# A four-layer kernel on one core: partial sums of the last stage in a new order, the residual sums of the first stage on GpSimd, and a new beginning of the first stage

## The chip, the cores and the metric

The kernel runs on one core of one Trainium2 chip. The time is that of the device in microseconds (us). Of the kernel before there are three runs with a time and one profiled execution. TensorE multiplies matrices (PE in the rows; its weight loads, PEld, run beside it), VectorE (DVE), ScalarE (ACT) and GpSimd (POOL) work element by element, and SyncE (SP) issues the transfers between the memory off the chip and the on-chip memory (SBUF). Matmul results land in PSUM banks. Each engine runs its own instructions in order and waits for the others by semaphores.

## The reference

The input is 8 sequences of 512 tokens of 512 floats. Four layers follow each other, each as `x = x + layernorm(layer(layernorm(x)))`:

```python
# 1: delta attention, 6 heads of 64: causal convolution of q, k, v, then a recurrence over the tokens
S = S * exp(g_t); u = b_t * (v_t - k_t @ S); S = S + outer(k_t, u); o_t = (q_t * scale) @ S
out = (rms(o) * o_norm_w * silu(gate)) @ Wo.T
# 2: y = rms_norm(relu(x @ W1)**2) @ W2, with ternary weights
# 3: causal attention with rotary positions, 16 heads of 32
# 4: the last stage: weights of 4 bits, one scale for each group of 128 inputs
gate_up = einsum('bsh,oh->bso', x, w_gu)      # 512 -> 2 * 1408
h = silu(gate) * up
y = einsum('bsi,hi->bsh', h, w_down)          # 1408 -> 512
y = y / rms(y)
```

## The kernel before

The layers run one behind the other, each over all 8 sequences, one sequence ("trip") after another. A tile is 128 partitions by the free size, so a sequence is 4 token tiles (TT = 4) and the 512 channels are 4 chunks (KC = 4). Every engine's program is written out by hand; its order is the order of the code, and there is no scheduler. A first trip, a last trip and a hardware loop over the trips between are built from one function `trip` for each engine.

**First stage (names `da_`).** A preparation block loads the weights `w_delta` in four chunks, scales them (`wf`, L420), and cuts each into a float16 high part (ScalarE, L412) and a low part (VectorE, L430); the same for `w_o` (L424, L414, L432). An engine goes on only when all engines have ended the block. Then `begin` of each engine treats sequence 0: layernorm of `x_in` (`front`: L173 to L188, a power on GpSimd L213, `normalise` L200), transposes (L223), cuts (L230, L235), the gates' matmuls (L575 to L577), nine projections with three convolution taps each on VectorE (L1190), the norms, the decay, the layernorm of sequence 1, and then, for each of the four chunks of 128 tokens, `differences` (PE L627, L628), their exponentials (ACT L942), products of keys and queries (PE L635), the matrices `NL` and `AT` (DVE L1228), and the turned and scaled values and keys `vn`, `kd` (L1249, L1253).

`trip(i)` then inverts the triangular blocks of sequence i (from `spread_rows`, L667, on), projects sequence i + 1 meanwhile, and ends with a loop over the four chunks c, which I call the chunk loop: state products (PE L735), right side (DVE L1294, `rhs` L1298), `solve` (PE L746, L749), solution copy (ACT), new state and output. In that loop VectorE also does, at c = 0, the residual sums of the sequence before (`post_add`, L285, four adds), and, at c = 1, the normalisation of sequence i + 2 (L200, four instructions). GpSimd squares the output of each chunk (`squares`, L1074) and prepares `decay_rows` (L1067). The buffer that the sums read (`post.tmp`) is the one that the normalisation writes (`ln.xln`).

**Last stage (names `fp_`).** A sequence goes through JC = 11 blocks of 128 hidden units. For each block j TensorE computes eight partial sums (4 chunks k of the input, gate and up for each), into a ring of four PSUM banks (`part`), because each has its own scale for a hidden unit. ScalarE copies the first gate and the first up sum with their scales into `g_acc` and `u_acc` (L2586), VectorE folds the other six in (L2649), in the order gate, up, gate, up. ScalarE computes `silu` (L2597), VectorE `h` (L2689), ScalarE its high half (L2605), GpSimd its low half (L2629), and TensorE multiplies block j - 1 by `w_down` (12 matmuls, L2526 to L2528). Between the folds VectorE does the norms of the sequence before and the sequence after. In the first sequence the 4-bit weights are decoded between the blocks: VectorE L2472, L2491, L2481, ScalarE L2464, L2461, GpSimd `w_lo` L2449.

```python
def fold(i, j, k, kind):                      # L2642, before
    n, acc = j * NPART + 2 * k + kind, (g_acc, u_acc)[kind]
    dve.wait_ge(ev["part_ready"].sem, ev["part_ready"].upto(i, n + 1))
```

## Time and profile before

| what | value |
|---|---|
| runs with a time | 3571.44, 3574.03, 3580.65 us, median 3574.03 us |
| profiled execution | 3581.15 us |
| its span, first to last instruction | 3579.3 us |
| mean granted TensorE clock | 0.914 of full speed |
| first load of `x_in` issued by SyncE | 2.35 us |
| busy share of the span | PE 85%, VectorE 69%, ScalarE 34%, GpSimd 25% |
| last stage | from 2888 us on: the first sequence to 3011 us, the next six about 78.4 us each, the last to the end |

A busy share is a mean over stages with different limits; what bounds a stretch is seen in the order of its instructions and in what ended each wait. A row of the timeline reads: start, duration, engine, line, operation, what is written and read, shape, count of instructions merged, and in square brackets the idle time of the engine before and what ended it.

### The profile page before, as it was taken

What the parts mean: (1) busy time and instruction counts of PE and PEld (TensorE: products, weight loads), DVE (VectorE), ACT (ScalarE), POOL (GpSimd) and SP (SyncE); (2) the same over time, 40 slices, a digit from 0 to 9 for tenths busy, and PEclk for the clock granted to TensorE, in tenths of its full rate; (3) what the DMA queues carried; (4) which work ended last, traced back from release to release, by engine and by line L of the source; (5) the groups of instructions that cost most, each with busy time, mean ns of one, the idle gap of its engine ahead of it and who ended that gap; (6) DMA issues with size and microseconds to landing.
All of it is one profiled execution on the core that took longest, in us unless ns stands there. A gap on an engine that the chain in (4) does not pass through costs nothing. (4 is left out here: it accounts for less than half of the span.)

```text
span 3579.3 us, 71842 instructions
## 1 busy us (share of the span) xinstructions
PE 3039.2 (85%) x27904; PEld 1699.8 (47%) x27904; DVE 2468.0 (69%) x4655; ACT 1231.2 (34%) x2278; POOL 890.5 (25%) x694
## 2 busy tenths in 40 slices
PE   4799999999998835999997888888888758999997
PEld 2577667677676722444443444444444313333332
DVE  4554755657556248888787667666766668899887
ACT  3133232342332124333332343334333424333343
POOL 0111311112113013777774111111111012111111
PEclk9799898999899557999999999999999879999999
DMA  2000100101000024000000000000000031000000
GB/s 88 13 13 3 37 25 15 37 2 37 25 2 25 25 82 165 1 0 0 0 0 22 1 2 2 2 2 1 2 2 1 1 82 33 12 12 23 12 12 24
DMA packets 37858, 75.38 MB, mean 21 GB/s; under 512 B 3896, under 2 KB 5944, under 8 KB 37560
## 3 DMA queue, kind: packets, MB, share of 16 engines
q1 hardware_dynamic: 37560, 71.20, 5.9%
q8 instruction: 213, 3.49, 0.4%
q14 instruction: 85, 0.70, 0.1%
HBM read 54.41 MB, written 16.78 MB: 20 GB/s over the span
## 5 line engine op out<-in xcount | busy, mean ns | idle before, releaser
L2543 PE MATMUL fp_part<-io_xT_hi,fp_w_gu 128*128 128x512 f16 x704 | 274.6, 390 | 75.0 <-ACT fp_g_acc L2586 38.6
L2544 PE MATMUL fp_part<-io_xT_lo,fp_w_gu 128*128 128x512 f16 x704 | 272.4, 387 | 0.0
L2129 ACT ACTIVATE ra_prob<-ra_t 128x512 f32<-128x512 f32 (+3 forms) x512 | 196.7, 438 | 164.8 <-PE ra_t L2008 160.9
L2239 DVE TENSOR_REDUCE ra_mx<-ra_s 128x1 f32<-128x128 f32 x448 | 194.1, 475 | 82.8 <-PE ra_s L1983 79.2
L1190 DVE SCALAR_TENSOR_TENSOR da_acc<-da_b,da_taps,da_acc 128x511 f32<-128x511 f32 (+2 forms) x216 | 160.3, 744 | 118.5 <-ACT da_acc L909 112.8
L2649 DVE SCALAR_TENSOR_TENSOR fp_g_acc<-fp_part,fp_gu_scl,fp_g_acc 128x512 f32<-128x512 f32 x264 | 195.6, 741 | 54.5 <-ACT fp_g_acc L2586 37.3
L2629 POOL TENSOR_TENSOR fp_h_lo<-fp_h,fp_h_hi 128x512 f16<-128x512 f32 x88 | 101.9, 1158 | 521.2 <-ACT fp_h_hi L2605 521.2
L1629 PE MATMUL tf_y<-tf_w,tf_h_hi 128*128 128x512 bf16 x512 | 195.5, 382 | 32.8 <-DVE tf_h_lo L1752 32.6
L1650 PE MATMUL tf_z<-io_xT_hi,tf_w 128*128 128x512 f16 x512 | 195.2, 381 | 9.9 <-PEq L1487 9.9
L1705 POOL TENSOR_TENSOR tf_sq<-tf_h 128x512 f32<-128x512 f32 x120 | 178.6, 1488 | 85.8 <-DVE tf_h L1747 84.6
L2649 DVE SCALAR_TENSOR_TENSOR fp_u_acc<-fp_part,fp_gu_scl,fp_u_acc 128x512 f32<-128x512 f32 x264 | 195.2, 739 | 0.0
L1651 PE MATMUL tf_z<-io_xT_lo,tf_w 128*128 128x512 f16 x512 | 195.0, 381 | 0.0
L1630 PE MATMUL tf_y<-tf_w,tf_h_lo 128*128 128x512 bf16 x512 | 194.9, 381 | 0.0
L2543 PEld LDWEIGHTS fp_part<-io_xT_hi,fp_w_gu 128*128 128x128 f16 x704 | 68.8, 98 | 246.2 <-ACT fp_g_acc L2586 58.8
L1676 ACT ACTIVATE tf_relu<-tf_z 128x512 f32<-128x512 f32 x128 | 76.4, 597 | 303.2 <-PE tf_z L1651 289.3
L1710 POOL TENSOR_TENSOR tf_total<-tf_total,tf_sq 128x512 f32<-128x512 f32 x120 | 169.3, 1411 | 9.4
L2597 ACT ACTIVATE fp_silu<-fp_g_acc 128x512 f32<-128x512 f32 x88 | 55.5, 630 | 333.9 <-DVE fp_g_acc L2649 333.9
L1747 DVE TENSOR_TENSOR tf_h<-tf_relu 128x512 f32<-128x512 f32 x128 | 132.3, 1034 | 52.2 <-ACT tf_relu L1676 48.3
L2023 PE MATMUL ra_at<-ra_prob,ra_val 128*32 128x512 f32 (+3 forms) x1024 | 162.5, 462 | 0.0
L2026 PE MATMUL ra_den<-ra_prob,ra_tally 128*32 128x512 f32 (+3 forms) x1024 | 162.5, 462 | 0.0
L1980 PE MATMUL ra_s<-ra_kT,ra_qT 64*128 64x128 f16 x448 | 77.1, 340 | 94.2 <-DVE ra_mx L2239 88.6
L1936 PE MATMUL ra_t<-rw_w_hi,io_xT_hi 128*128 128x512 f16 x384 | 146.4, 381 | 11.4 <-PEq L134 11.1
(373 smaller groups left out, 8063.7 us busy)
## 6 DMA issues: line engine op xcount, KB each, us to landing
fp_words<-fp_words SPq DMA_DIRECT2D x33, 256.0 KB
da_x_in<-x SPq DMA_DIRECT2D x8, 1024.0 KB, 5.6
da_x_res<-x SPq DMA_DIRECT2D x8, 1024.0 KB, 5.5
mixed<-da_x_res SPq DMA_DIRECT2D x8, 1024.0 KB, 4.3
io_x<-mixed SPq DMA_DIRECT2D x8, 1024.0 KB, 13.3
out<-io_x SPq DMA_DIRECT2D x8, 1024.0 KB, 4.3
tq_stage<-W_fc_T SPq DMA_DIRECT2D x16, 256.0 KB, 5.2
tq_stage<-W_proj_T SPq DMA_DIRECT2D x16, 256.0 KB, 2.7
```

Source lines behind the costliest of these rows:

```text
L1629: pe.matmul(y_ps[t][:, :], hh[:, n % 2, tok], w2[:, n, :], start=(n == 0), stop=False)
L1630: mm = pe.matmul(y_ps[t][:, :], hl[:, n % 2, tok], w2[:, n, :], start=False, stop=(n == HC0 - 1))
L1650: pe.matmul(z_ps[n % 2][:, :], w1[:, k, hid], ln.hi[:, k, :], start=(k == 0), stop=False)
L1651: mm = pe.matmul(z_ps[n % 2][:, :], w1[:, k, hid], ln.lo[:, k, :], start=False, stop=(k == KC - 1))
L1705: pool.tensor_tensor(total[:, :] if n == 0 else sq[:, :], h[:, n % 2, :], h[:, n % 2, :], ALU.mult).then_inc(ev["sq_ready"].sem, 1)
L1710: pool.tensor_tensor(total[:, :], total[:, :], sq[:, :], ALU.add).then_inc(ev["total_ready"].sem, 1)
L2023: pe.matmul(at_ps[a_ * HD:(a_ + 1) * HD, k * P:T], val[:, k, 2 * j + e, :], wedge(j, e, k), start=(k == 0), stop=(k == TT - 1))
L2129: act.activation(wedge(j, e, k), t_ps[step(j, k, e) % RING][:, k * P:T], ACT.Exp, scale=SCORE_SCALE).then_inc(ev["exp_done"].sem, 1)
L2239: dve.reduce_max(mx[:, j % 2, t, e:e + 1], banks[e][:, 0:(t + 1) * P], AX).then_inc(ev["mx_ready"].sem, 1)
L2543: pe.matmul(out[:, :], codes, ln.hi[:, k, :], start=True, stop=False)
L2544: pe.matmul(out[:, :], codes, ln.lo[:, k, :], start=False, stop=True).then_inc(ev["part_ready"].sem, 1)
L2649: dve.scalar_tensor_tensor(out=acc[:, j % 2, :], in0=part_ps[n % RINGS][:, :], scalar=gu_scl[:, n:n + 1], in1=acc[:, j % 2, :], op0=ALU.mu ...
```

## The change

Three parts. In the last stage the order of a block's partial sums becomes gate 0, gate 1, up 0, up 1, gate 2, gate 3, up 2, up 3. ScalarE copies three of them (gate 0, up 0 into `u_acc`, up 1 into `u_more`), GpSimd adds `u_more` to `u_acc`, VectorE folds five. ScalarE's copies of the up sums of block j + 1 now stand behind the high half of block j. VectorE takes a pending norm step after the first fold, one after the third and the rest behind `h`.

In the first stage's chunk loop GpSimd does the four residual sums at c = 0, ahead of `squares`; the normalisation of sequence i + 2 is spread, tiles 0 and 1 at c = 1, tile 2 at c = 2, tile 3 at c = 3.

At the beginning the layernorm, the transposes and the cuts of sequence 0 move into the preparation block; the weights are cut from the staged values with the scale in the instruction, without `wf`; the large transfers are issued ahead of the small ones. In `begin` the layernorm of sequence 1 moves in between the convolutions, `differences` of a chunk waits for the exponentials of the chunk before instead of its values and keys, and values and keys are turned in two other banks.

```diff
+            @block.tensor
+            def _(pe):
+                ln.turned.open(pe)
+                ln.transposes(pe, 0)
             @block.scalar
-                act.wait_ge(consts_in, 16 * len(small))
+                ln.hi_cut.open(act)
+                act.wait_ge(a_in, 16)
                 act.activation(neg_a[:, :], a_log[:, :], ACT.Exp).then_inc(a_ready, 1)
                 for k in range(KC):
-                    act.wait_ge(wf_ready, k + 1)
-                    act.activation(w_hi[:, k, :], wf[:, k, :], ACT.Copy).then_inc(hi_ready, 1)
+                    act.wait_ge(w_in[k], 16)
+                    act.activation(w_hi[:, k, :], stage[:, k, :], ACT.Copy, scale=WS).then_inc(hi_ready, 1)
+                    if k == 0:
+                        ln.cut_hi(act, 0)
...
             @block.vector
-                for k in range(KC):
-                    dve.wait_ge(w_in[k], 16)
-                    dve.tensor_scalar(wf[:, k, :], stage[:, k, :], WS, None, ALU.mult).then_inc(wf_ready, 1)
+                dve.wait_ge(x_loaded, 16)
+                ln.normalise(dve, 0)
...
-            def differences(i, c):
+            def differences(i, c, apart=False):
                 wait(pe, ev["rg_ready"], i, c + 1)
-                if c >= 1:
+                if c >= 1 and apart:
+                    wait(pe, ev["e_ready"], i, 2 * c)
+                elif c >= 1:
                     wait(pe, ev["vn_ready"], i, c)
                     wait(pe, ev["kd_ready"], i, c)
...
             def trip(i, par, first, last, ahead):
                 nxt, prv = at(i, 1), at(i, -1)
+                if first:
+                    wait(pe, ev["vn_ready"], i)
...
+            def post_add(i):
+                pool.wait_ge(res_loaded, 16 * (i + 1) if isinstance(i, int) else i[0] * 16 + 16 * (i[1] + 1))
+                for t in range(TT):
+                    wait(pool, post.y_read, i, t + 1)
+                    pool.tensor_tensor(x_res[:, t, :], x_res[:, t, :], post.tmp[:, t, :], ALU.add).then_inc(post.x_done.sem, 1)
...
                     if not last and c + 1 < TT:
                         decay_rows(nxt, c + 1)
+                    if not first and c == 0:
+                        post_add(prv)
                     squares(i, c)
...
-                    if not first and c == 0:
-                        post_add(prv)
-                    if ahead and c == 1:
-                        normalise(at(i, 2))
+                    if ahead:
+                        for t in ((), (0, 1), (2,), (3,))[c]:
+                            if t == 0 and not first:
+                                wait(dve, post.x_done, prv)
+                            ln.apply(dve, at(i, 2), t)
...
+        ORDER = ((0, 0), (0, 1), (1, 0), (1, 1), (0, 2), (0, 3), (1, 2), (1, 3))
...
+                    pool.wait_ge(ev["started"].sem, ev["started"].upto(i, 3 * (j + 1)))
+                    pool.tensor_tensor(u_acc[:, j % 2, :], u_acc[:, j % 2, :], u_more[:, j % 2, :], ALU.add).then_inc(ev["summed"].sem, 1)
                     pool.wait_ge(ev["hi_ready"].sem, ev["hi_ready"].upto(i, j + 1))
...
-                    for k in range(1, KC):
-                        for kind in range(2):
-                            fold(i, j, k, kind)
-                        if k < KC - 1 and between:
-                            between.pop(0)()
-                    while between:
+                    fold(i, j, 1, "started", 3 * j + 1)
+                    if between:
                         between.pop(0)()
+                    fold(i, j, 4, "folded", 5 * j + 1)
+                    fold(i, j, 5, "folded", 5 * j + 2)
+                    if between:
+                        between.pop(0)()
+                    fold(i, j, 6, "summed", j + 1)
+                    fold(i, j, 7, "folded", 5 * j + 4)
```

On ScalarE, in the first sequence of the last stage, one block stands in the program before like this:

```order
L2586 ACTIVATE fp_g_acc<-fp_part,fp_gu_scl 128x512
L2586 ACTIVATE fp_u_acc<-fp_part,fp_gu_scl 128x512
L2605 ACTIVATE fp_h_hi<-fp_h 128x512
L2597 ACTIVATE fp_silu<-fp_g_acc 128x512
L2464 ACTIVATE fp_w_gu<-fp_bits 128x512 x2
L2461 ACTIVATE fp_w_hi<-fp_val 128x512
```

In the changed program the same engine and block read:

```order
L2611 ACTIVATE fp_g_acc<-fp_part,fp_gu_scl 128x512
L2642 ACTIVATE fp_h_hi<-fp_h 128x512
L2611 ACTIVATE fp_u_acc<-fp_part,fp_gu_scl 128x512
L2611 ACTIVATE fp_u_more<-fp_part,fp_gu_scl 128x512
L2634 ACTIVATE fp_silu<-fp_g_acc 128x512
L2489 ACTIVATE fp_w_gu<-fp_bits 128x512 x2
L2486 ACTIVATE fp_w_hi<-fp_val 128x512
```

The copy of the up sum has moved behind the high half, and a second one stands behind it.

On GpSimd, in a trip of the first stage (`rg` is the decay rows, `nk` the key norms, `sq` the squares of a chunk's output), the program before has:

```order
L1067 TENSOR_TENSOR da_rg<-da_mats,da_g 128x768
L1094 TENSOR_TENSOR da_nk<-da_norms,da_root 128x24
L1067 TENSOR_TENSOR da_rg<-da_mats,da_g 128x768
L1074 TENSOR_TENSOR da_sq<-da_o 128x384
L1067 TENSOR_TENSOR da_rg<-da_mats,da_g 128x768
L1074 TENSOR_TENSOR da_sq<-da_o 128x384
```

The changed program has, at the same place:

```order
L1087 TENSOR_TENSOR da_rg<-da_mats,da_g 128x768
L1120 TENSOR_TENSOR da_nk<-da_norms,da_root 128x24
L1087 TENSOR_TENSOR da_rg<-da_mats,da_g 128x768
L1116 TENSOR_TENSOR da_x_res<-da_x_res,da_ln_x 128x512 x4
L1094 TENSOR_TENSOR da_sq<-da_o 128x384
L1087 TENSOR_TENSOR da_rg<-da_mats,da_g 128x768
L1094 TENSOR_TENSOR da_sq<-da_o 128x384
```

The four residual sums have come in between the decay rows of chunk 1 and the squares of chunk 0.

On VectorE the preparation block before reads:

```order
L420 TENSOR_SCALAR dq_wf<-dq_stage 128x1548 x4
L424 TENSOR_SCALAR dq_wf_o<-dq_stage_o,dq_o_w 128x1536
L425 CAST da_future<-dq_future 128x128
L427 TENSOR_SCALAR da_neg_a<-da_neg_a 128x6
L430 TENSOR_TENSOR da_w_lo<-dq_wf,da_w_hi 128x1548 x4
L432 TENSOR_TENSOR da_wo_lo<-dq_wf_o,da_wo_hi 128x1536
```

The changed block on VectorE begins with the layernorm (its last three instructions, the product, the cast and the cut of `w_o`, are left out here):

```order
L173 BN_STATS da_ln_stats<-da_x_in 128x6 x4
L180 COPY da_ln_counts<-da_ln_stats 128x4
L182 BN_AGGR da_ln_mv<-da_ln_stats 128x2 x4
L188 TENSOR_SCALAR da_ln_ve<-da_ln_mv 128x4
L200 TENSOR_SCALAR da_ln_x<-da_x_in,da_ln_mv,da_ln_rs 128x512 x4
L437 TENSOR_SCALAR da_neg_a<-da_neg_a 128x6
L440 SCALAR_TENSOR_TENSOR da_w_lo<-dq_stage,da_w_hi 128x1548
L235 TENSOR_TENSOR da_xT_lo<-da_recur,da_xT_hi 128x512
L235 TENSOR_TENSOR da_xT_lo<-da_b,da_xT_hi 128x512 x3
L440 SCALAR_TENSOR_TENSOR da_w_lo<-dq_stage,da_w_hi 128x1548 x3
```

The four scalings (L420) are gone, and the layernorm and the cuts of sequence 0 have moved ahead of most of the weights.

## Rows read from the trace of the kernel before

**Rows 1.** Timeline of the first 45 us: VectorE, ScalarE and TensorE.
```profile
14.86 1.49 ACT L412 ACTIVATE da_w_hi<-dq_wf 128x1548 f16<-128x1548 f32 x1 [3.97 <-DVE dq_wf L420]
...
29.31 1.75 DVE L432 TENSOR_TENSOR da_wo_lo<-dq_wf_o,da_wo_hi 128x1536 f16<-128x1536 f32 x1
...
33.35 2.41 DVE L173 BATCH_NORM_STATS2 da_ln_stats<-da_x_in 128x6 f32<-128x512 f32 x4
...
37.67 1.92 DVE L200 TENSOR_SCALAR da_ln_x<-da_x_in,da_ln_mv,da_ln_rs 128x512 f32<-128x512 f32 x4 [1.22 <-POOL da_ln_rs L213]
...
44.69 0.34 PE L575 MATMUL da_b<-da_w_hi,da_xT_hi 128*128 128x396 f16 x1 [1.42 <-DVE da_xT_lo L235]
```

**Rows 2.** Page, transfers: what, times issued, size, median us to landing.
```profile
da_x_in<-x SPq DMA_DIRECT2D x8, 1024.0 KB, 5.6
```

**Rows 3.** Timeline of 84 to 110 us: VectorE, GpSimd, TensorE, while sequence 0 is set up.
```profile
84.05 0.20 DVE L1195 TENSOR_SCALAR da_norms<-da_qs 128x48 f32<-128x48 f32 x1
...
88.48 0.18 DVE L1206 TENSOR_TENSOR da_g<-da_zz,da_neg_a 128x24 f32<-128x24 f32 x1
...
93.77 4.16 POOL L1094 TENSOR_TENSOR da_nk<-da_norms,da_root 128x24 f32<-128x24 f32 x1
97.89 1.47 POOL L1067 TENSOR_TENSOR da_rg<-da_mats,da_g 128x768 f32<-128x768 f32 x1
...
99.51 0.48 PE L627 MATMUL da_b<-da_future,const_ident 128*128 128x384 bf16 x1 [9.35 <-POOL da_rg L1067]
...
109.63 0.48 PE L627 MATMUL da_b<-da_future,const_ident 128*128 128x384 bf16 x1 [3.62 <-DVE da_kd L1253]
```

**Rows 4.** Windows: stretch, length, busy us (count) PE, PEld, DVE, ACT, POOL, clock, DMA.
```profile
100.00:110.00 10.00, 6.38 (x25) 3.68 (x25) 4.12 (x14) 0.98 (x2) 1.47 (x1) 0.67 0.02 7
...
3168.40:3246.80 78.40, 74.39 (x326) 28.34 (x325) 69.94 (x115) 30.37 (x53) 14.85 (x13) 1.00 0.04 13
```

**Rows 5.** Timeline of VectorE, chunk loop of trip 3, 665 to 706 us.
```profile
665.44 0.56 DVE L1298 TENSOR_TENSOR da_rhs<-da_vn,da_decayed 128x384 f32<-128x384 f32 x1
...
672.66 3.46 DVE L285 TENSOR_TENSOR da_x_res<-da_x_res,da_ln_x 128x512 f32<-128x512 f32 x4
...
677.55 0.56 DVE L1298 TENSOR_TENSOR da_rhs<-da_vn,da_decayed 128x384 f32<-128x384 f32 x1
...
705.15 0.56 DVE L1298 TENSOR_TENSOR da_rhs<-da_vn,da_decayed 128x384 f32<-128x384 f32 x1
```

**Rows 6.** Timeline of TensorE, trip 3: the solve of chunk 1, the last transposes.
```profile
678.36 1.51 PE L746 MATMUL da_recur<-da_rhs,da_X 64*64 64x64 f32 x12 [2.44 <-DVE da_rhs L1298]
...
705.96 0.88 PE L746 MATMUL da_recur<-da_rhs,da_X 64*64 64x64 f32 x12 [0.19 <-DVE da_rhs L1298]
...
712.01 0.66 PE L223 MATMUL da_b<-const_ident,da_ln_x 128*128 128x128 f32 x4 [0.88 <-DVE da_AT L1228]
```

**Rows 7.** Timeline of VectorE, chunk loop of trip 0, which has no residual sums.
```profile
227.49 0.56 DVE L1298 TENSOR_TENSOR da_rhs<-da_vn,da_decayed 128x384 f32<-128x384 f32 x1
...
261.09 0.56 DVE L1298 TENSOR_TENSOR da_rhs<-da_vn,da_decayed 128x384 f32<-128x384 f32 x1
```

**Rows 8.** Timeline of GpSimd, trip 3, the squares of chunk 0.
```profile
671.27 0.83 POOL L1074 TENSOR_TENSOR da_sq<-da_o 128x384 f32<-128x384 f32 x1 [7.25 <-DVE da_o L1310]
```

**Rows 9.** One line's instructions: count, ns min/median/max, first and last start.
```profile
L1158 DVE TENSOR_TENSOR da_o<-da_o,da_rn x32: 549/1441/1450, 275.7 to 1273.6; 128x384 f32<-128x384 f32 x32
L1710 POOL TENSOR_TENSOR tf_total<-tf_total,tf_sq x120: 1261/1324/2664, 1393.6 to 1903.0; 128x512 f32<-128x512 f32 x120
```

**Rows 10.** Timeline of the last stage's first sequence, one block: ScalarE, VectorE, GpSimd.
```profile
2939.38 0.68 ACT L2586 ACTIVATE fp_u_acc<-fp_part,fp_gu_scl 128x512 f32<-128x512 f32 x1
...
2939.59 0.75 DVE L2649 SCALAR_TENSOR_TENSOR fp_g_acc<-fp_part,fp_gu_scl,fp_g_acc 128x512 f32<-128x512 f32 x1 [1.02 <-ACT fp_g_acc L2586]
...
2944.46 0.69 DVE L2689 SCALAR_TENSOR_TENSOR fp_h<-fp_u_acc,fp_silu 128x512 f32<-128x512 f32 x1
...
2941.76 1.16 POOL L2449 TENSOR_TENSOR fp_w_lo<-fp_val,fp_w_hi 128x512 f16<-128x512 f32 x1
```

More of the change, by code:

```diff
@@ L368, in delta_attention @@
         nroot = s.sb("nroot", [P, TT * GH], F32)
+        B = [s.ps(f"b{k}") for k in range(6)]
+        qs_ps, re_ps = s.ps("qs"), s.ps("recur")
+        ln = LayerNormFront(s, None, ident, half, banks=[re_ps, B[0], B[1], B[2]], x_at=lambda i, t: x_in[:, t, :])
         with ExitStack() as prep:
             z = Scope(nc, prep, "dq")
-            stage, wf = z.sb("stage", [P, KC, NW], F32), z.sb("wf", [P, KC, NW], F32)
+            stage = z.sb("stage", [P, KC, NW], F32)
             stage_o, wf_o = z.sb("stage_o", [P, GC, D], F32), z.sb("wf_o", [P, GC, D], F32)
@@ L388, in _ @@
                 load_x(sp, 0, x_in, x_loaded)
+                sp.dma_start(a_log[:, :], a["A_log"].partition_broadcast(P)).then_inc(a_in, 16)
+                for k in range(KC):
+                    sp.dma_start(stage[:, k, :], w_v[k]).then_inc(w_in[k], 16)
                 for dst, src in small:
                     sp.dma_start(dst, src).then_inc(consts_in, 16)
-                for k in range(KC):
-                    sp.dma_start(stage[:, k, :], w_v[k]).then_inc(w_in[k], 16)
                 sp.dma_start(stage_o[:, :, :], a["w_o0"].rearrange("(c p) n -> p c n", p=P)).then_inc(wo_in, 16)
@@ L468, in delta_attention @@
         S, t3 = s.sb("S", [P, GC, GD], F32), s.sb("t3", [P, GC, GD], F32)
-        B = [s.ps(f"b{k}") for k in range(6)]
-        qs_ps, re_ps = s.ps("qs"), s.ps("recur")
-        ln = LayerNormFront(s, None, ident, half, banks=[re_ps, B[0], B[1], B[2]], x_at=lambda i, t: x_in[:, t, :])
         post = LayerNormPost(s, None, half, tmp=ln.xln, x_at=lambda i, t: x_res[:, t, :])
@@ L764, in begin @@
             def begin():
-                ln.transposes(pe, 0)
-                ln.wait_parts(pe, 0)
                 for t in range(TT):
@@ L1054, in trip @@
                         cut_output(i, k, RING[k])
+                    if not first:
+                        wait(act, post.x_done, prv)
                     for t in range(TT):
@@ L2555, in trip @@
                             pe.wait_ge(lo_cut, j - 1)
-                    for k in range(KC):
-                        for kind in range(2):
-                            partial(i, j, kind, k)
+                    for q in range(NPART):
+                        partial(i, j, q)
                     if 1 <= j < JC - 1:
```

137 lines of the change are left out of this document (74 added, 63 removed).

## The prediction

> **What bounds the kernel now.** I read the page's busy shares first, then the windows by stage, then the timelines of the three places that the diff touches. No engine is full, so each place has its own limit.
>
> At the beginning, TensorE's first matmul of the gates starts only at 44.69 us [rows 1]: the preparation ends (last cut from 29.31 to 31.06), and only then come the layernorm of sequence 0 (33.35 to 39.59), transposes and cuts. While sequence 0 is set up the engines take turns [rows 3]: `g` is there at 88.66, but GpSimd starts the first decay rows at 97.89, because it first waits for the statistics of sequence 1 and then does the key norms (4.16). The start of `differences` repeats after 10.12 us (99.51, 109.63), and 3.62 of that TensorE waits for `kd`.
>
> In the chunk loop VectorE carries the chain: its right side releases TensorE's solve. In trip 3 the chain goes from `rhs` of chunk 0 to `rhs` of chunk 3 in 39.71 us, with 3.46 of residual sums inside [rows 5]. The solve behind them waited 2.44 and then took 1.51 for the same 12 matmuls that take 0.88 in chunk 3 [rows 6]: the late right side costs its wait, and TensorE then ran at the lower of its two levels. Trip 0, without sums but with the normalisation, needs 33.60 for the same stretch [rows 7].
>
> In the last stage a middle sequence takes 78.40, of which TensorE is busy 74.39 and VectorE 69.94 [rows 4]: TensorE is nearly full, so little is to be had. In the first sequence the chain is a ring: VectorE decodes and waits 1.02 for ScalarE's copy before its first fold at 2939.59, then folds until `h` at 2944.46 [rows 10].
>
> **The beginning.** (a) Preparation. A load of `x_in` lands 5.6 after its issue [rows 2]; it is still the first, issued at 2.35, so the layernorm runs from about 8.0 and, at its old length of 6.24 [rows 1], ends at 14.2. Transposes and the cuts of the high halves need as long as before: from 39.59 to 44.69 all of it took 5.1, so to 19.3. Behind ScalarE's cuts come three chunks of weights at 1.49, to 23.8, the last low half on VectorE and then `w_o`: product, high half, low half. I price the three VectorE passes with the row of 1.75 and the ScalarE pass with 1.49 [rows 1], 6.7 in all: the block ends at 30.5. The old start of the gates, 44.69, becomes about 30.8: **-13.9**. Bounds: -16 if the passes overlap better, -10 if a transfer is late. TensorE has then idled over 10 us; in the set-up loop, where it idles much, the window shows a clock of 0.67 [rows 4], so I add **+2** for gates that start at the lower level (0 to 4).
>
> (b) The layernorm of sequence 1 now stands between convolutions. VectorE has slack there, but its two pieces are long: **+1** for the last convolution (0 to 3). The projections wait only for the convolution three before, which covers the rest; without that cover it would be the 6.2 that the layernorm takes.
>
> (c) GpSimd's key norms can start when the norms are written, 84.25, and end after 4.16 at 88.4, before `g` at 88.66 [rows 3]. The decay rows then start at 88.7 instead of 97.89: **-9.2** (-7 to -9.5).
>
> (d) `differences` no longer waits for `kd`. What stays of the 10.12 is TensorE's own 6.50 in a row; VectorE is busy 4.12 in 10 us there [rows 3, 4]. With TensorE denser its clock may rise; between 4.1 and 6.5, nearest to TensorE, I take 6.0: three periods give **-12.4** (-10.5 to -15). The first trip now waits for the last `vn` ahead of all transposes: **+0.7**.
>
> Sum of the beginning: -13.9 + 2 + 1 - 9.2 - 12.4 + 0.7 = **-31.8**, bounds -24 and -38.
>
> **The residual sums.** GpSimd does four adds of 128x512; the nearest row in place and in float32 takes 1.32 [rows 9], so 5.3, and GpSimd sat idle 7.25 before the squares of chunk 0 [rows 8]: they fit, and `squares`, queued behind them, and `decay_rows` of chunk 2 behind that, are not late. Without that gap the 5.3 would fall on them. VectorE loses 3.46 from chunk 0. But the right side (`rhs`, two inputs in SBUF) and the state's decay now run beside GpSimd's adds, and the trace has no row for that; the nearest is the output scaling, also with two inputs in SBUF, 0.55 alone and 1.44 in its median [rows 9]. I take 1 us of delay in chunk 0 (0 to 2).
>
> The Trainium skill (SBUF — State Buffer, section "Who interferes with whom") says that a VectorE instruction with two SBUF inputs and a GpSimd instruction that reads SBUF take turns on one port pair, the later one blocked for the whole instruction. The row of 0.55 and 1.44 agrees with it. By that rule the sum stays as it is; if there were no such lock it would be about 5 us lower.
>
> The normalisation leaves chunk 1 in parts: two instructions there, one in chunk 2, one in chunk 3. So the stretch of 39.71 gets shorter by the removed sums, by the waits behind them and by part of the slow matmuls. At the least 2.5 (sums less the delay), at the most 9.4 (the sums, the wait of 2.44, and some 3.5 as an estimate for the slow matmuls, of which the solve's 1.51 - 0.88 is one of several groups in a chunk). Trip 0 shows 33.60 with the whole normalisation in chunk 1 and no sums; I take that: -6.2 with the 1 us inside it, since the spread gains about as much.
>
> Against it: the last tile is now normalised behind chunk 3, and all transposes of the next trip wait for all four tiles. Before, three of the four groups of transposes ran early, and only the fourth (0.66) waited for `AT` [rows 6]. Now `spread_rows` starts later by three groups of about 0.5 and one normalisation of about 0.5: **+2.0** per trip, in trips 0 to 5.
>
> So trips 1 to 5 (five alike): 5 x (-6.2 + 2.0) = **-21**; trip 0: spread against late transposes, **0**; trips 6 and 7: **-2** together. Sum **-23**, bounds -3 and -39.
>
> **The last stage.** First sequence: ScalarE's gate copy ends at 2939.5, the high half now follows at once, then the two up copies, done by 2941.2 by the row of 0.68, each starting 0.57 behind the one before. GpSimd does the low half from 2940.05, the next `w_lo` (1.16 each) to 2942.3 and only then the new add, at 1.32 to 2943.7 [rows 9, 10]. Folds 6 and 7 wait for it, so `h` starts at 2943.7 + 2 x 0.75 = 2945.2 instead of 2944.46: +0.75 in each of ten blocks, **+7.5** (+4 to +11). One fold fewer buys nothing there, since VectorE waits.
>
> Other seven sequences: without `w_lo` the add ends before VectorE wants it; eleven folds fewer on VectorE (8.1 at 0.74) can give back at most TensorE's idle 4.0 [rows 4], and only in blocks where norm steps make VectorE late. Two folds now wait directly for their predecessor, and GpSimd's second instruction meets more norm steps. I take -1.5 a sequence (+0.5 to -4): **-10.5**. Sum of the stage **-3**, bounds -24 and +15.
>
> **Sum.** -31.8 - 23 - 3 = -57.8. From the profiled execution's own 3581.15 that is 3523.3. The median of the runs shown, 3574.03, is 7.1 below it; against that I predict **3516**.
>
> **Rivals.**
> *The chunk loop doesn't pay.* TensorE stays at the lower level there, as in chunk 1 of trip 3, and the late transposes take back the rest: the residual term is -3. Time 3536. For it: some solve is slow in each trip; against: trip 0.
> *The chunk loop pays in full*, every solve at 0.88: -39 instead of -23, time 3500. For it: the 2.44 wait goes; against: trip 0 still needs 33.60.
> *The new add in the ring of the last stage* makes it slower than before: ScalarE's up copies, GpSimd's low half, the add and the last two folds form a chain from one `h` to the next, and if GpSimd's add takes 1.5 or is held up by norm steps, every block pays as the first sequence does. At 0.75 in all 88 blocks that is +66 instead of -3: 3516 + 69 = 3585, slower than before. It decides from (57.8 - 3) / 88 = 0.62 us a block. For it: the ring is longer by an add; against: without decoding nothing stands between low half and add, and TensorE's own time for a block covers the chain.
> *The beginning does half:* a late transfer or a slow clock eats the earlier start of the gates. -17 instead of -32: 3531. For it: the transfers are the same bytes; against: `x_in` is still first.
>
> **How the numbers follow.** Forecast 0.55 (own range 3505 to 3528), chunk loop doesn't pay 0.17, pays in full 0.15, add in the ring 0.05, half a beginning 0.08. The range is 3494 to 3540: it takes in the two chunk-loop cases and the half beginning, and leaves out mixtures beyond them and the ring. From no change a measurement of this kernel tells about 0.3%, 10.7 us: faster 0.94, same 0.03, slower 0.03, the last two from the ring case and mixtures of misses.
>
> **What would show it.** Gates' first matmul near 31; first `differences` near 79, period near 6; chunk loops of trips 1 to 5 near 33 with `spread_rows` 2 later behind the last `AT`; GpSimd's adds near 1.3 and the squares not late; first sequence of the last stage near 131 long instead of 123, the middle ones near 77. I am wrong if chunk loops stay at 38 or more, or if a middle sequence of the last stage takes over 79.

## The result and the profile after

The change measured 3544.72 us (median of 4 runs, 3536.87 to 3547.39) beside 3577.34 for the kernel before; ratio 0.9905, 95% interval 0.9879 to 0.9930. That is 33 us faster, where 58 were forecast, and 5 beyond 3540, the end of the range. Measured a second time beside the kernel before, it was 3537.23, ratio 0.9892 (0.9877 to 0.9907), just inside the range; the forecast of 3516 was too low by 29 and by 21. The profiled execution took 3543.76, its span 3542.0, against 3581.15 and 3579.3 before: -37.3 in the spans. The readings below divide these 37.3.

The beginning came as forecast. Timeline of the change, start of the program to the end of the set-up of sequence 0, one row each of VectorE, TensorE and GpSimd, then TensorE's products of two chunks:

```profile
27.80 1.76 DVE L450 TENSOR_TENSOR da_wo_lo<-dq_wf_o,da_wo_hi 128x1536 f16<-128x1536 f32 x1 [1.41 <-ACT da_wo_hi L429]
...
29.88 0.49 PE L590 MATMUL da_b<-da_w_hi,da_xT_hi 128*128 128x396 f16 x1 [11.74 <-PEq L374]
...
76.26 1.47 POOL L1087 TENSOR_TENSOR da_rg<-da_mats,da_g 128x768 f32<-128x768 f32 x1 [0.26 <-DVE da_g L1233]
...
91.52 1.57 PE L652 MATMUL da_b<-da_qk 64*128 64x256 f32 x12 [1.02 <-DVE da_AT L1255]
...
96.53 1.57 PE L652 MATMUL da_b<-da_qk 64*128 64x256 f32 x12 [1.02 <-DVE da_AT L1255]
```

The first matmul of the gates stands at 29.88 instead of 44.69 [rows 1], the first decay rows at 76.26 instead of 97.89, the set-up repeats after 5.01 instead of 10.12 [rows 3].

The chunk loop got shorter too, but its neighbours changed. Timeline of the change, trip 3: GpSimd's adds and squares, then VectorE from the right side of chunk 0 to the first step of the small inverses of the next trip:

```profile
615.36 5.24 POOL L1116 TENSOR_TENSOR da_x_res<-da_x_res,da_ln_x 128x512 f32<-128x512 f32 x4
...
627.09 0.83 POOL L1094 TENSOR_TENSOR da_sq<-da_o 128x384 f32<-128x384 f32 x1 [6.48 <-DVE da_o L1337]
...
617.83 1.65 DVE L1325 TENSOR_TENSOR da_rhs<-da_vn,da_decayed 128x384 f32<-128x384 f32 x1
...
619.41 1.41 DVE L1328 TENSOR_TENSOR da_t<-da_S,da_et 128x192 f32<-128x192 f32 x1
...
631.42 0.56 DVE L1325 TENSOR_TENSOR da_rhs<-da_vn,da_decayed 128x384 f32<-128x384 f32 x1
631.90 0.35 DVE L1328 TENSOR_TENSOR da_t<-da_S,da_et 128x192 f32<-128x192 f32 x1
...
651.29 0.56 DVE L1325 TENSOR_TENSOR da_rhs<-da_vn,da_decayed 128x384 f32<-128x384 f32 x1
...
658.02 0.54 DVE L200 TENSOR_SCALAR da_ln_x<-da_x_in,da_ln_mv,da_ln_rs 128x512 f32<-128x512 f32 x1
...
665.41 0.39 DVE L1284 SCALAR_TENSOR_TENSOR da_X<-da_b,da_cols 128x168 f32<-128x168 f32 x1 [1.82 <-PE da_b L684]
```

From right side to right side the loop takes 651.29 - 617.83 = 33.46, where it took 39.71 [rows 5]. Beside the adds, which end at 620.60, the right side takes 1.65 and the state's decay 1.41; one chunk later they take 0.56 and 0.35. The squares still wait 6.48 for VectorE, so they are not late. Then the cost: the fourth tile of the normalisation (658.02) comes behind the last chunk, and the small inverses start 14.12 behind the last right side; before it was 10.7, from the right side of [rows 5] at 705.15 to this row of the kernel before:

```profile
715.84 0.39 DVE L1257 SCALAR_TENSOR_TENSOR da_X<-da_b,da_cols 128x168 f32<-128x168 f32 x1 [0.59 <-PE da_b L667]
```

Timeline of TensorE in the change there, the transposes and `spread_rows`, and the window of the transposes (stretch, length, busy us and count of PE, PEld, DVE, ACT, POOL, granted clock, DMA):

```profile
658.61 1.11 PE L223 MATMUL da_recur<-const_ident,da_ln_x 128*128 128x128 f32 x4 [2.66 <-DVE da_ln_x L200]
659.52 2.71 PE L223 MATMUL da_b<-const_ident,da_ln_x 128*128 128x128 f32 x12
662.16 5.23 PE L684 MATMUL da_b<-da_NL,da_pick 32*32 32x168 f32 x224
...
658.61:662.10 3.49, 3.49 (x16) 3.27 (x16) 2.15 (x5) 1.79 (x3) 2.57 (x1) 0.51 0.60 174
```

All four groups now wait, 2.66, and they need 3.55 (658.61 to 662.16), some 0.9 a group at a granted clock of 0.51, where before only the last group came so late and needed 0.66 [rows 6].

More windows of the change: the chunk loop of trip 2, the way behind that of trip 3, the stretch ahead of trip 7's chunk loop (from the first step of its small inverses to its first right side), then the first, a middle and the last sequence of the last stage, each from the high half of its first `h` to that of the next (the last to the end):

```profile
477.91:507.39 29.48, 27.09 (x285) 21.08 (x285) 25.09 (x68) 5.37 (x10) 8.45 (x8) 1.00 0.21 73
651.29:665.41 14.12, 11.27 (x171) 10.02 (x172) 9.28 (x25) 2.88 (x5) 5.00 (x2) 0.88 0.24 77
1089.15:1177.27 88.12, 74.23 (x1255) 66.66 (x1244) 27.92 (x59) 12.35 (x21) 13.28 (x11) 0.63 0.01 2
...
2876.86:2989.71 112.85, 85.78 (x326) 32.37 (x326) 83.15 (x139) 50.38 (x89) 38.41 (x32) 0.86 0.22 55
3144.87:3222.46 77.59, 72.01 (x326) 29.62 (x324) 67.56 (x105) 37.37 (x63) 30.16 (x24) 1.00 0.04 14
3455.52:3542.00 86.48, 66.22 (x284) 25.46 (x282) 61.52 (x98) 32.48 (x54) 28.61 (x23) 0.91 0.07 25
```

A granted clock of 1.00 is 2.4 GHz, 0.50 is 1.2 GHz: 0.88 over 14.12 us means 3.4 us at the lower level. The same three stretches of the last stage took 104.60, 78.43 and 83.55 before; windows of the first and the last:

```profile
2920.67:3025.27 104.60, 82.77 (x326) 31.12 (x325) 87.16 (x151) 44.04 (x78) 24.78 (x21) 0.90 0.23 59
3495.75:3579.30 83.55, 63.94 (x283) 25.64 (x282) 64.20 (x108) 25.17 (x44) 14.71 (x13) 0.92 0.07 26
```

The first sequence shows why it lost 8; timeline of one block there, GpSimd and then VectorE's last two folds:

```profile
2877.56 1.16 POOL L2670 TENSOR_TENSOR fp_h_lo<-fp_h,fp_h_hi 128x512 f16<-128x512 f32 x1 [7.48 <-ACT fp_h_hi L2642]
2878.67 1.16 POOL L2474 TENSOR_TENSOR fp_w_lo<-fp_val,fp_w_hi 128x512 f16<-128x512 f32 x1
2879.78 1.27 POOL L2666 TENSOR_TENSOR fp_u_acc<-fp_u_acc,fp_u_more 128x512 f32<-128x512 f32 x1
...
2881.16 1.60 DVE L2687 SCALAR_TENSOR_TENSOR fp_u_acc<-fp_part,fp_gu_scl,fp_u_acc 128x512 f32<-128x512 f32 x2 [1.23 <-POOL fp_u_acc L2666]
```

The add stands behind `w_lo`, and VectorE waits 1.23 for it.

For all profiled executions the delta stage can be cut in three kinds of stretches, by VectorE's rows: the **loop**, from the right side of chunk 0 to that of chunk 3 (eight); the **way**, from there to the first step of the small inverses (seven); the **rest**, from there to the next trip's first right side (seven). In the table: where the first right side stands, the sums of the three with the time that TensorE spent at its lower level in them (stretches with a granted clock of 0.50), and the three lengths of the last stage (all us, one profiled execution each).

| kernel | first right side | loops (low) | ways (low) | rests (low) | last stage: first, middle, last |
|---|---|---|---|---|---|
| before | 227.5 | 304.8 (140.9) | 78.5 (4.3) | 646.7 (89.7) | 104.6, 78.4, 83.6 |
| the change | 193.3 | 264.4 (82.9) | 98.5 (30.7) | 659.0 (108.7) | 112.9, 77.6, 86.5 |
| 1 beginning alone | 191.3 | 307.9 (150.2) | 80.6 (8.1) | 642.1 (82.5) | 104.9, 78.4, 83.6 |
| 2 without the last stage | 187.9 | 258.7 (67.5) | 95.9 (23.9) | 652.1 (92.7) | 104.9, 78.4, 83.6 |
| 3 tiles 2 + 2 | 193.1 | 263.0 (75.8) | 77.7 (3.4) | 658.1 (102.3) | 112.8, 77.6, 85.0 |
| 4 tiles in chunk 1 | 187.5 | 284.9 (115.8) | 78.5 (4.2) | 649.9 (93.0) | 114.0, 77.6, 86.7 |
| 5 combined | 190.9 | 264.4 (79.4) | 80.6 (10.2) | 647.4 (78.7) | 104.8, 78.4, 83.6 |
| 6 the change again | 195.6 | 258.8 (69.2) | 95.2 (20.5) | 650.2 (92.1) | 112.8, 77.6, 85.0 |
| 7 filled last trip | 193.2 | 267.4 (86.7) | 77.7 (3.4) | 670.6 (115.6) | 103.5, 78.4, 83.6 |
| 8 interleaved | 201.5 | 275.2 (109.2) | 77.7 (3.4) | 686.1 (147.5) | 104.9, 78.4, 83.5 |
| 9 add first | 191.0 | 263.0 (76.5) | 80.4 (10.2) | 645.6 (78.2) | 104.0, 77.7, 84.8 |
| 10 order alone | 187.3 | 265.0 (79.6) | 80.4 (10.2) | 647.9 (88.8) | 109.5, 84.5 to 86.2, 89.8 |
| 11 sums on VectorE | 191.3 | 276.5 (96.4) | 80.5 (10.1) | 644.1 (80.5) | 105.0, 78.4, 83.5 |
| 12 sums split | 188.2 | 256.7 (64.7) | 80.4 (10.2) | 656.4 (99.3) | 103.6, 78.4, 83.6 |

The change against before: first right side -34.2, loops -40.4, ways +20.1, rests +12.4, up to the second stage's first weights -1.0, between the stages -0.7, last stage +8.25 - 4.7 + 2.9 = +6.5; together -37.3. By the terms of the forecast the same are -31.8, -35, +12, 0, 0, 0 and -3.

### The profile page after: what moved, and what is told of

The parts are those of the page before. It is cut to its first block and busy times, and to the rows that moved or that the text cites. A ratio compares the mean times of both kernels' runs of the same rounds, so it can differ in the third digit from the quotient of the medians.

```text
span 3542.0 us, 71794 instructions
## 1 busy us (share of the span) xinstructions
PE 3018.3 (85%) x27904; PEld 1702.8 (48%) x27904; DVE 2440.3 (69%) x4535; ACT 1286.5 (36%) x2366; POOL 1046.0 (30%) x810
## 5 line engine op out<-in xcount | busy, mean ns | idle before, releaser
L721 PE MATMUL da_b<-da_X,da_PB 64*64 64x32 f32 x2304 | 156.1, 233 | 0.3
L723 PE MATMUL da_b<-da_PB,da_X 64*64 64x32 f32 x2304 | 156.1, 233 | 0.0
```

## The experiments

Medians of different groups were taken at different times, so the ratio to the kernel before counts, which ran beside each. Experiments 1 to 4, 5 to 8 and 9 to 12 ran together. All keep the reference's computation; experiment 7 adds matmuls whose results nobody reads.

**Experiment 1: the beginning alone.** The hunks of the residual sums and of the last stage are taken back:

```diff
-                    if not first and c == 0:
-                        post_add(prv)
                     squares(i, c)
...
-        ORDER = ((0, 0), (0, 1), (1, 0), (1, 1), (0, 2), (0, 3), (1, 2), (1, 3))
```

> Only the part of the change at the beginning; residual sums and last stage as before. Theory from the two traces: right side of the first chunk stands at 193.33 instead of 227.49, so this part alone gives -34.2, and nothing behind it changes: near 3543. By the prediction's sum for this part (-31.8): 3545.5. Rival: TensorE's clock later in the stage depends on when the trips start, so some of the gain is lost or added behind: 3535 or 3553.

Measured: 3545.17, ratio 0.9888 (0.9858 to 0.9919). The first right side stands at 191.3, -36; behind it loops +3 and rests -5, nothing of size. The beginning alone is as fast as the whole change: the other two parts, as the change makes them, add up to about nothing.

**Experiment 2: without the last stage's part.**

```diff
-        ORDER = ((0, 0), (0, 1), (1, 0), (1, 1), (0, 2), (0, 3), (1, 2), (1, 3))
...
-                    pool.tensor_tensor(u_acc[:, j % 2, :], u_acc[:, j % 2, :], u_more[:, j % 2, :], ALU.add).then_inc(ev["summed"].sem, 1)
```

> The change without its third part: the last stage as before. The traces put the last stage at +5.9 (first sequence +8.2, six middle ones -0.8 each, the end +3): the time should fall by 6, to 3539. By the prediction (-3 for the stage) it would rise by 3, to 3548.

Measured: 3523.97, ratio 0.9847 (0.9817 to 0.9878). It fell, so the part costs time and doesn't give 3. The size by medians, 0.9892 (experiment 6) less 0.9847, is 16 us, uncertain by some 12; by the last stage's own length in the traces it is 665.1 - 658.9 = 6 (first, six middle ones and last). The rest is the delta stage (the first of the four), whose instructions are the same and which in this execution let the second stage start at 1263.8 instead of 1285.8.

**Experiments 3 and 4: where the tiles stand.**

```diff
-                        for t in ((), (0, 1), (2,), (3,))[c]:
+                        for t in ((), (0, 1), (2, 3), ())[c]:
```

(experiment 4: `((), (0, 1, 2, 3), (), ())[c]`)

> The whole change, but the tiles of the normalisation stand two in chunk 1 and two in chunk 2, none in chunk 3. Theory of the late tile: TensorE's transposes for the next trip wait for the fourth tile; without it the way from the last right side to the first step of the small inverses falls from 14.1 back to 10.7 in six trips (-20), and stretches at TensorE's lower level behind the pause go with it (-5 to -10): 3515 to 3525. Rival: the slow start of a trip comes from TensorE's lower level that the shorter chunk loop leaves behind, not from the tile: the way stays at 13 or more, time 3538 to 3545.

> The whole change, but all four tiles of the normalisation stand in chunk 1, as before the change. Theory of the late tile: as for two and two in the way behind the chunk loop (10.7), but chunk 1 gets longer by two instructions of 0.54, so chunk loops near 33.6 where they are 29.5 now (trips 0 and 2): 3520 to 3530. Rival (lower level left behind by the shorter chunk loop): 3540 to 3550.

Measured: 3518.43, ratio 0.9809 (0.9781 to 0.9838), and 3533.03, ratio 0.9864 (0.9835 to 0.9893). Experiment 3, timeline of VectorE and TensorE behind the chunk loop of trip 3:

```profile
648.47 1.00 DVE L200 TENSOR_SCALAR da_ln_x<-da_x_in,da_ln_mv,da_ln_rs 128x512 f32<-128x512 f32 x2
650.89 0.56 DVE L1325 TENSOR_TENSOR da_rhs<-da_vn,da_decayed 128x384 f32<-128x384 f32 x1
...
661.60 0.39 DVE L1284 SCALAR_TENSOR_TENSOR da_X<-da_b,da_cols 128x168 f32<-128x168 f32 x1 [0.59 <-PE da_b L684]
...
655.85 1.04 PE L223 MATMUL da_b<-const_ident,da_ln_x 128*128 128x128 f32 x8
657.76 0.66 PE L223 MATMUL da_b<-const_ident,da_ln_x 128*128 128x128 f32 x4 [0.88 <-DVE da_AT L1255]
```

With the last tile one chunk earlier, three groups of transposes run early again, the last takes 0.66, and the way is 10.71. The ways fall from 98.5 to 77.7 while the loops stay (263.0): the late tile cost 17 to 21 by itself, and its rival (a lower level left behind by the shorter loop) falls. Experiment 4 has the same short ways, but its loops need 284.9, and its time lies 3 above what was expected for it.

**Experiment 5: both repairs.** Experiment 3 with the last stage of the kernel before.

> The beginning and the residual sums of the change, tiles two and two, last stage as before the change: experiment 3 without the third part. Theory: the parts add up, so 6 less than experiment 3 (3518.4): near 3512. Rival: where a trip starts decides about TensorE's level, and single parts don't add up to better than 10 us: 3505 to 3525.

Measured: 3504.82, ratio 0.9804 (0.9786 to 0.9821); the change in the same group 0.9892. This version beats both kernels, the change by 32 us: 15 to 18 from the ways, 5 to 6 from the last stage, the rest from loops and rests that differ between executions anyway (next). The ratios of experiments 3 and 5 (0.9809 and 0.9804) are too coarse to show the last stage's part; the 5 to 6 are read from its length in the traces.

**Experiment 6: the change again.** No edit.

> The change itself once more, beside its parts. The medians of the first two comparisons put the third part at 3544.7 - 3524.0 = 21, the traces at 6. If the traces are right, the change lies 6 above experiment 2, and the rest of the 21 was that they were timed apart: 3530 to 3540 here. If the medians are right: 3545.

Measured: 3537.23, ratio 0.9892 (0.9877 to 0.9907), inside the 3530 to 3540 that the traces had led to expect, and not the 3545 of the medians. Its profiled execution has a span of 3526.6, 15.4 less than the first one, with the same instructions: rests 650.2 instead of 659.0, loops 258.8 instead of 264.4, the last sequence 85.0 instead of 86.5, at 92.1, 69.2 and fewer us of lower level. So of the +12.4 in the rests only 3.5 are left here.

**Experiments 7 and 8: what keeps TensorE's level up.**

```diff
+            def fill(n):
+                for k in range(n):
+                    pe.matmul(B[5][:, :], w_hi[:, 0, 0:P], ln.hi[:, 0, :], start=True, stop=True)
...
                         for g_ in range(GROUPS):
                             level_xy(i, n, g_)
+                            fill(4)
```

> Experiment 5 with 64 matmuls of 128x512 more in the last trip of the delta stage, whose results nobody reads: 36 between the levels of the inverses and 28 in the chunk loop. In the traces so far TensorE runs at its lower level for about 48 of the 81 us ahead of that chunk loop and all of its 38.1. Theory: the level falls because there are only 64x32 matmuls and waits there; with wide matmuls between them it stays up, 81 falls to about 65 and 38.1 to about 30, although the added ones cost 64 x 0.22 = 14, partly in waits: about -20 against experiment 5. Rival: the level there doesn't depend on what TensorE does, or waits set the time: the added matmuls cost 5 to 20.

```diff
-                        project(nxt, n, RING[n - 3])
                         for g_ in range(GROUPS):
...
+                                some_project(n, RING[n - 3], PARTS[g_])
                                 level_xy(i, 4, g_)
```

> Experiment 5 with the matmuls of projections 3 and 4 and of the second gates spread between the three groups of 64x32 matmuls that stood in one row beside them; same instructions, other order. Theory: in the dense part of trips 0 to 5 the level falls behind a row of small matmuls alone (experiment 3 spends some 54 us of the six trips at the lower level there, for about 27 more us); with wide ones between them most of that goes: -10 to -25 against experiment 5. Rival: the level falls there whatever the order, and convolutions come later: 0 to +8.

Measured: 3530.28, ratio 0.9860 (0.9843 to 0.9877), and 3558.03, ratio 0.9933 (0.9912 to 0.9954): the theory fell in both. In experiment 7 its rival fits, priced at 5 to 20: the trace shows 15 in the last trip, the ratios some 20 in all. In experiment 8, 53 us slower than experiment 5, the rival's +8 is far exceeded too. Windows of experiment 7, the rest ahead of the last trip's loop and that loop, and of experiment 5 the same two:

```profile
1072.99:1170.65 97.66, 85.75 (x1295) 64.54 (x1284) 27.73 (x59) 12.12 (x21) 14.94 (x12) 0.67 0.01 2
1170.65:1209.01 38.36, 37.11 (x236) 28.12 (x237) 11.01 (x21) 1.47 (x3) 4.17 (x5) 0.50 0.15 55
```

```profile
1062.83:1145.16 82.33, 68.26 (x1255) 61.56 (x1244) 27.89 (x59) 12.34 (x21) 13.28 (x11) 0.68 0.01 2
1145.16:1183.26 38.10, 28.40 (x216) 26.18 (x216) 11.01 (x21) 1.47 (x3) 4.17 (x5) 0.50 0.17 56
```

The added matmuls (with two more waits of TensorE, left out of the cut above) cost 15 ahead of the loop and 0.3 in it, but the clock stayed: 0.50 with TensorE busy 37.11 of 38.36. In experiment 8 the rests needed 686.1 and 147.5 of them at the lower level. Windows, the rest behind trip 2, experiment 8 and then 5:

```profile
525.89:631.40 105.51, 102.34 (x1486) 73.05 (x1476) 51.51 (x104) 38.49 (x68) 19.97 (x15) 0.87 0.01 2
```

```profile
508.93:606.61 97.68, 93.56 (x1484) 69.17 (x1472) 51.68 (x104) 38.48 (x68) 19.96 (x15) 0.95 0.01 2
```

Same instructions, in smaller portions: clock 0.87 instead of 0.95 and 8 us more. Here wide matmuls in one row did better than the same ones between small ones.

**Experiment 9: the add first.** Experiment 3, and GpSimd's queue in the last stage turned round:

```diff
+                    pool.wait_ge(ev["started"].sem, ev["started"].upto(i, 3 * (j + 1)))
+                    pool.tensor_tensor(u_acc[:, j % 2, :], u_acc[:, j % 2, :], u_more[:, j % 2, :], ALU.add).then_inc(ev["summed"].sem, 1)
                     if first:
                         decode_between(pool, decode_pool, j)
```

> The whole change with two repairs: tiles two and two (as experiment 3), and in the last stage GpSimd does the new add ahead of the weights' low half and of the roots instead of behind them. Theory: in the first sequence the last two folds wait 1.23 for the add only because w_lo (1.16) stands ahead of it; the first sequence falls from 112.8 to about 102, below the 104.8 of before, and the middle ones stay at 77.6: 8 to 11 less than experiment 3, 3 to 6 less than experiment 5 (ratio to before near 0.979). Rival: the three copies on ScalarE are the longer way, or w_lo is late in its turn: first sequence stays at 110 or more.

Measured: 3510.06, ratio 0.9811 (0.9791 to 0.9831), the same as experiments 3 and 5 within the intervals; its profiled span, 3493.7, is the shortest of all. The last stage's lengths repeat well enough between executions (see the table) to be read from the trace: first sequence 104.0 instead of 112.8, and the stage as a whole 3 below that of the kernel before. Timeline of a block in the first sequence, GpSimd and VectorE's last folds:

```profile
2879.15 1.15 POOL L2670 TENSOR_TENSOR fp_h_lo<-fp_h,fp_h_hi 128x512 f16<-128x512 f32 x1 [7.89 <-ACT fp_h_hi L2642]
2880.30 1.27 POOL L2660 TENSOR_TENSOR fp_u_acc<-fp_u_acc,fp_u_more 128x512 f32<-128x512 f32 x1
2881.53 1.16 POOL L2474 TENSOR_TENSOR fp_w_lo<-fp_val,fp_w_hi 128x512 f16<-128x512 f32 x1
...
2881.67 1.60 DVE L2687 SCALAR_TENSOR_TENSOR fp_u_acc<-fp_part,fp_gu_scl,fp_u_acc 128x512 f32<-128x512 f32 x2 [0.38 <-POOL fp_u_acc L2660]
```

The wait of 1.23 is 0.38 here: the place in the queue cost the first sequence its 8.

**Experiment 10: the order alone.** Experiment 3 without the third copy and the add; up 1 is folded by VectorE again. The up copy behind the high half and the new places of the norm steps stay, so "the order" means all of these together:

```diff
-                copy_part(i, j, 3, u_more)
...
+                    fold(i, j, 3, "started", 2 * j + 2)
                     fold(i, j, 4, "folded", 6 * j + 1)
```

> Experiment 3, but of the last stage only the new order: gates ahead of ups, two copies on ScalarE and six folds on VectorE as before the change, no add on GpSimd. If the add's place in the queue costs the first sequence its 8, it goes back to 104 to 106; if the order does, it stays at 112. If the fold that VectorE loses is what the middle sequences gain (78.4 to 77.6), they go back to 78.4 or above; if the order gains it, they stay at 77.6.

Measured: 3565.82, ratio 0.9971 (0.9953 to 0.9989). The first sequence, 109.5, lies between the two branches of the expectation: 4.9 of its loss come with the order, without any add. Middle sequences take 84.5 to 86.2, far above the 78.4 that losing the moved fold was to give back. TensorE's longer waits for VectorE in the six middle sequences (us in total, times, longest), experiment 10, the change, and the kernel before:

```profile
PE fp_part L2575 <- DVE fp_u_acc L2683: 50.1, 72, 1.5
PE fp_part L2575 <- DVE fp_g_acc L2683: 12.0, 30, 0.9
```

```profile
PE fp_part L2575 <- DVE fp_g_acc L2687: 14.9, 40, 0.9
PE fp_part L2575 <- DVE fp_u_acc L2687: 8.6, 24, 0.6
```

```profile
PE fp_part L2543 <- DVE fp_g_acc L2649: 9.4, 20, 0.6
```

With the new order TensorE waits much longer for VectorE to free a bank, and the moved fold takes that back. The lists hold only the longer waits, so their totals (62, 23.5 and 9.4) can't be subtracted: the kernel before has many short ones instead. From the starts of TensorE's matmuls, beyond the 0.217 us from one to the next at full pace, it is held up by 99.1 in experiment 10, 52.6 in the change and 57.6 before, and these differences match the lengths (512.5, 465.8 and 470.5). The part is two large amounts against each other, +6 to +8 and -7 to -9 a sequence, not a small one.

**Experiment 11: the sums back on VectorE.** Experiment 5 without GpSimd's four adds and with

```diff
+                    if not first and c == 0:
+                        post_add(prv)
                     if ahead:
                         for t in ((), (0, 1), (2, 3), ())[c]:
```

> Experiment 5 with the residual sums back on VectorE in chunk 0, tiles two and two. It tells what the move to GpSimd gives by itself. By the prediction VectorE's 3.46 and the waits behind them are worth some 6 in each of trips 1 to 5: chunk loops go from 29.8 to 35.3 back to 36 to 39, +15 to +30 against experiment 5. Rival: the spread of the tiles did it, and GpSimd's adds hold VectorE up by as much as they take from it: within 8 of experiment 5.

Measured: 3518.96, ratio 0.9837 (0.9809 to 0.9865). Timeline of VectorE, trip 3:

```profile
606.74 0.56 DVE L1317 TENSOR_TENSOR da_rhs<-da_vn,da_decayed 128x384 f32<-128x384 f32 x1
613.96 3.46 DVE L285 TENSOR_TENSOR da_x_res<-da_x_res,da_ln_x 128x512 f32<-128x512 f32 x4
618.84 0.56 DVE L1317 TENSOR_TENSOR da_rhs<-da_vn,da_decayed 128x384 f32<-128x384 f32 x1
...
642.34 0.56 DVE L1317 TENSOR_TENSOR da_rhs<-da_vn,da_decayed 128x384 f32<-128x384 f32 x1
```

The loop takes 35.60 with the 3.46 of sums inside. By the sums of the loops, one profiled execution each, the spread of the tiles alone gives 307.9 - 276.5 = 31 (experiment 1 to 11), and GpSimd's taking the sums another 276.5 - 264.4 = 12 (11 to 5), between the two branches of the expectation. The ratios give 18 and 12, uncertain by some 15 and 12. Without the spread the sums' move gives 307.9 - 284.9 = 23 (1 to 4): the two overlap.

**Experiment 12: the sums in two pairs.** Experiment 5, with each tile of the normalisation waiting for its own sum, and with

```diff
-                    if not first and c == 0:
-                        post_add(prv)
+                    if not first and c < 2:
+                        post_add(prv, (2 * c, 2 * c + 1))
```

> Experiment 5 with GpSimd's four adds in two pairs, ahead of the squares of chunk 0 and of chunk 1. In chunk 0 of trips 1 and 3 the right side took 1.65 instead of 0.56 beside the adds, and the state's decay 1.42 instead of 0.35. Theory: what lies in the way is the collision in chunk 0; with the adds in pairs it is shorter: -4 to -10 against experiment 5. Rival: the collision only moves to chunk 1, or is hidden by TensorE's lower level there: -3 to +5.

Measured: 3509.82, ratio 0.9816 (0.9797 to 0.9835), not told apart from experiment 5. The loops are 8 shorter (256.7), the rests 9 longer (656.4) with 99.3 instead of 78.7 at the lower level. Whether the second follows from the first or is the scatter seen in experiment 6 stays open.

## Why the prediction was wrong

Its direction and the beginning held; the sum of -57.8 failed at two of its terms, the late transposes and the last stage, and a third amount was not in it.

**The beginning, -31.8: right in its sum, with parts that offset each other.** Measured -34.2 at the first right side (-31.9 in experiment 6, -36.2 in experiment 1). (a) The gates start at 29.88 where about 30.8 was said. (b) and (c) The first decay rows stand 21.6 earlier, where (a) to (c) give -20.1. (d) The period is 5.01, not 6.0, and three of them, from the first `vn` to the last, gave -15.5, a little beyond the working's own bound of -15: TensorE's products follow each other at about full clock, and `AT` is now what it waits for, 1.02. Against that, the way from the last `vn` to the first step of the small inverses took 2.0 more, where 0.7 was said, and trip 0 behind it 1.5 more.

**The chunk loops, -6.2 in trips 1 to 5: right in size, wrong in cause.** Measured -6.2, -11.5, -6.3, -5.8 and -5.2; trip 0 gave -4.1 where its spread was set against its late transposes at 0. The prediction took 6.2 for the removed sums and said that the spread gains "about as much" as GpSimd's adds cost. Experiment 11 points the other way: by the loops most of the gain is the spread's, so that the size came out right in part by luck. VectorE's 3.46 were worth 12 in all loops together, partly since GpSimd's adds hold up the state's decay by 1.1 in each of six trips, and in two of them, trips 1 and 3, the right side by 1.1 as well (rows above); the 1 us taken for that delay was right in four trips and half of it in two. Much of both gains goes with TensorE's level: the time at the lower one falls from 150.2 (experiment 1) to 96.4 (11) and 79.4 (5). If all work there takes as much longer as 1.51 for 0.88 [rows 6], that is worth some 22 and 7, as an estimate. What keeps the level up in the loops is not shown.

**The late transposes, +2.0 in each of six trips: this term failed in size.** In most trips it measured +3.4: the way went from 10.7 to 14.1. The mechanism was right, and the normalisation at 0.5 too: the first late transpose starts 7.32 behind the right side instead of 6.86. What was mis-sized is the three groups of transposes at 0.5 each. That is their price at the higher level (two groups took 1.04 in experiment 3); but TensorE now waits 2.66 with nothing to do and then needs 3.55 for four groups at a granted clock of 0.51, 2.9 more than the 0.66 of the one late group before. All ways together cost +20.1 (16.7 in experiment 6) instead of +12; trip 2, whose way took 14.65 before already, gave -0.4, and trip 0 gave +4.3. Experiment 3 takes that away with one tuple. The Trainium skill (TensorE: Matmul & The Clock Gate, section "HAM oscillation — how this bites in real kernels") says that waits between bursts of matmuls let the clock fall back, so that the next burst starts at the lower level; the trace agrees here (2.66 of waiting, then 0.51).

**The last stage, -3: this term failed in sign.** It measured +6.5 (+4.8 in experiment 6). The first sequence's +7.5 was right to a us, by the mechanism named, an add queued behind `w_lo` (+8.25; experiment 9 takes it away). What failed is the -1.5 for each of the other seven: the six middle ones gave -0.8 each and the last one cost +2.9 (+1.4 in experiment 6). Of the 2.9, 1.4 lie in its eleven blocks, and 1.1 of that in the last one, which takes 5.65 instead of 4.57; experiment 10, which has no add, takes 5.90 there, so it comes with the order. The other 1.5 stand behind the last block, where no instruction changed, and are absent in experiments 3 and 6. The working took the idle time of TensorE for the limit and the shorter work of VectorE for the gain, and put nothing for TensorE's waits in the new order, which alone loses 6 to 8 a sequence (experiment 10). The moved fold gives back 7 to 9, so that what is left is a small difference of two large amounts.

**Not in the sum: the rests, +12.4.** There the change moves nothing, but TensorE ran 108.7 us at its lower level instead of 89.7. Most of this is scatter between executions. From trip 0 to trip 5 the rests of experiments 3, 5, 7, 9 and 10, whose instructions are the same up to there, sum to 577, 565, 573, 563 and 566; the kernel before has 568 and the change 571. What remains behind trip 6 was 9 us in one execution of the change and 2 in the other. The forecast was made against a single execution, and its range had no room for 10 us of this kind.

Added up for the profiled execution: forecast -57.8, measured -37.3; of the 20.5 between them the ways take 8, the last stage 9.5 and the rests 12.4, the beginning and loops give back 2.4 and 5.4, stretches between the stages 1.7. The rival that came nearest in time, 3536, isn't what happened: the chunk loop did pay, and what ate it lay beside it. The ring of the last stage was a rival for all sequences at once; it happened in the first sequence.

## What to carry to other kernels

When work is spread over slots, price its last piece by who waits for the whole set: here 0.5 us of VectorE in the last slot held all of TensorE's transposes, and moving it one slot forward was worth half of what the change gained. When work moves to another engine, read that engine's queue at the place: in the last stage's first sequence the same add cost 8 us behind another instruction and nothing ahead of it. Where a change pairs a reordering with an offload, price each alone, since a small sum can be two large amounts; and where TensorE's level differs between executions, compare stretches of several executions before a cause is named.

## What the runs showed of the hardware

The lower level comes without much recorded idle time too. In the loop of experiment 7 TensorE was busy 37.11 of 38.36 us, with 216 matmuls of 64 columns in float32 and 20 wide ones in float16 between them, and the granted clock was 0.50 throughout. The Trainium skill (TensorE: Matmul & The Clock Gate, section "What's actually happening") says that activity of TensorE releases the higher level; this stretch, busy by its records, doesn't show that, and the measurement decides. Busy by the records is not the same as a full array: in the stretch below each 64x32 matmul is recorded with 0.28 us, while the next one starts about 0.03 behind it. Filling gaps with wide matmuls didn't help, and mixing them into rows of small ones (experiment 8) raised the time at the lower level in the rests from 78.7 to 147.5. In the change itself there is a stretch where the level fell though TensorE's records show no gap. Windows of the change, just ahead of it and inside:

```profile
412.00:416.00 4.00, 4.00 (x95) 3.66 (x94) 2.29 (x4) 1.83 (x3) 0.00 (x0) 1.00 0.01 4
416.20:426.40 10.20, 10.20 (x121) 7.16 (x118) 2.10 (x6) 0.00 (x0) 0.00 (x0) 0.50 0.01 2
```

TensorE is busy all through. Ahead of the fall, from 413.6 on, it did 64x32 matmuls in float32, and four of them went from taking 0.12 us to 0.21; the level rose again behind 128x512 ones in float16. What decides it was not settled.

GpSimd's adds make VectorE's instructions with two inputs in SBUF wait: 0.56 became 1.65 and 0.35 became 1.41 (trip 3 above), while the folds of the last stage, with one input in PSUM, need 0.75 beside an add as they do without one.
